# Between the chunk steps: the late work of the pair ahead first in each engine's order, and the time steps' transposes as two of the fills

## The chip, the cores and the metric

One Trainium2 chip; the program runs on all 8 of its cores, each on its own eighth of the batch, with no traffic between them. The metric is the device time of the slowest core in microseconds. A core's engines run side by side, each through its own instructions strictly in the order written: TensorE (PE; matmuls and transposes into the accumulator banks `ps`), VectorE (DVE), ScalarE (ACT), GpSimd (POOL) and SyncE (SP, which only starts transfers). They wait for one another by semaphores.

## The reference

```python
x = x + _L0_conv_ref(_gn(x), ...)            # a recurrence over 63 diagonals of the image
t = _to_tokens(x)                            # 1024 tokens of 64 channels for each image
t = t + _L1_attn_ref(_ln_t(t), ...)          # two state-space scans, forward and backward, summed
t = t + _L1_ffn_ref(_ln_t(t), ...)           # 8 experts, the best 2 of each token, weighted
...
def _mamba3(x, in_proj, conv_w, conv_b, A_log, dt_bias, D, norm_w, out_proj):
    z, xbc, dt = jnp.split(x @ in_proj, ...)
    xh, Bm, Cm = jnp.split(_silu(conv(xbc)), ...)
    dt = softplus(dt + dt_bias)              # the time steps
    y = _ssd(xh, dt, -exp(A_log), Bm, Cm) + xh * D
    yg = y * _silu(z)
    yn = yg * rsqrt(mean(yg * yg) + EPS) * norm_w
    return yn @ out_proj
```

Everything is float32 outside, and the images are 64x32x32, 64 of them.

## The kernel before

**Stages.** A core has 8 images. After the recurrence it takes them as four pairs, (0,0) to (3,0). For each pair two stages follow one another on every engine: `front`, which projects the tokens, applies the short convolution and prepares the scan's operands, and `chunks`, the scan itself in 8 steps of 128 tokens. What is left of a pair after its scan (output norm and projection, second layer norm, routing, experts) is its late work. The late work of pair n runs inside the `front` of pair n+1, which the code calls "ahead"; that of the last pair runs alone, in `late`. So there are four fronts, the first without late work and three with it.

**What sets the order.** Each engine's `front` loops over a step number j. At step j comes first fill j, then the front's own operations that the table `SCHED` puts at j (`OWN`), then the late operations that it puts at j (`LATE`); -1 stands ahead of fill 0. A fill is one accumulator bank filled by TensorE and emptied by one reader; four banks are used in turn, so fill j waits for the reader of fill j-4 (a `z` fill, whose two of a pair run at once, for that of j-3). The fills, in order, are 4 `bc` (L575), 8 `x` (L580, two matmuls each), 8 `z` (L583), 8 `e` (L587), 4 `bt` and 8 `xt` (both L591, four transposes each): 40. ScalarE reads all of them (`bc`, `x`, `z` at L1028, `e` at L1032, `bt` at L1034) but the `xt`, which VectorE multiplies by the time steps (L1415).

**The front's own chain.** Time steps and decays go through VectorE: two scans (`dt_scan`, L1368), two splits into bfloat16 parts (`split_0`, `split_1`, L1374 to L1379), `split_rows` (L1382), `to_end` (L1387, L1389) and, after ScalarE's exponential L1049 (`decay_end`), `dt_rows` (L1401). ScalarE makes `U` from the splits (L1042, `own_rows`), GpSimd makes `V` in eight operations (L1699). `turn_dt` (at step 26) turns the time steps by 8 transposes into two banks of their own, and ScalarE copies them to `ZT` (L1054).

**The late chain.** TensorE sums squares and projects out (L602); VectorE scales (L1428) and adds the two ways (L1433); TensorE turns the sum (`turn_sum`, L631); VectorE adds it to the residual (L1442), then the mean (L1321), the centring (L1327) and, after ScalarE's squares (L986), the variance (L1331); GpSimd takes the root (L1705, L1707); VectorE scales (L1346); TensorE turns the result (`turn_experts`, L525), ScalarE copies it (L1075), TensorE makes the routing logits (`route`, L648 and L649); VectorE selects in 21 small operations (`select`, L1466 to L1488); TensorE turns the shares (L658), ScalarE copies them (L1084), and then the experts run: in each of 8 steps TensorE spreads shares (L667), VectorE multiplies the inputs by them (L1499) and TensorE adds the experts' products (L683, with a base at L673 and L676). `chunks` starts, on TensorE at L838, when the last `xt` has been multiplied.

## Time and profile before

| | |
|---|---|
| median of 3 runs | 648.74 us (647.05 to 649.37) |
| the profiled execution's own time | 650.2 us |
| its span, on the slowest core (core 3) | 648.4 us |
| spans of the 8 cores | 644.4 to 648.4 us |
| TensorE busy with matmuls | 523.9 us (81%) |
| VectorE, ScalarE, GpSimd busy | 434.0, 332.3, 251.8 us |
| first front, without late work | about 143 to 190 us |
| three fronts with late work | from 243.2, 364.8 and 486.2 us |

Times below are microseconds from the start of the span on core 3, with the line of the kernel before. "PEclk" is the share of TensorE's full clock that was granted: 1.00 is 2.4 GHz, 0.50 is 1.2 GHz. A matmul in float32 shows as two rows.

### The profile page before, as it was taken

The numbers are of one execution on the slowest core, as the hardware profiler recorded it, in microseconds if no ns is written. First come the engines' busy times: TensorE is split into PE (matmuls) and PEld (weight loads), VectorE is DVE, ScalarE is ACT, GpSimd is POOL, SyncE is SP. The second block draws the span as 40 slices with busy tenths as digits, with TensorE's granted clock in tenths as the row PEclk, the third lists the DMA queues.
The fourth block names the chain that finished last, engine by engine and source line by source line (L and its number), as shares of the span: only waits on it lengthen the run. The fifth ranks groups of instructions, "written<-read, shape, count | busy, mean of one in ns | idle before, by whom it ended". The sixth has DMA issues, their size and how long they took to land.

```text
span 648.4 us, 19002 instructions; the slowest of 8 cores (644.4 to 648.4 us)
## 1 busy us (share of the span) xinstructions
PE 523.9 (81%) x8040; PEld 323.3 (50%) x8040; DVE 434.0 (67%) x894; ACT 332.3 (51%) x738; POOL 251.8 (39%) x349
## 2 busy tenths in 40 slices
PE   0059999728987879979898998998879979898477
PEld 0057776612356662445476533636762435486251
DVE  0647778635527975867778565876965868686774
ACT  0065555446474578582345885604578572257310
POOL 0114565300626860332377207107750332397000
PEclk9999999857876989989888898796889889899879
DMA  8300001110500100620110023201000620100021
GB/s 216 111 3 5 4 5 51 44 45 8 122 0 2 36 3 0 130 65 1 34 35 4 2 41 89 67 1 34 3 3 2 130 60 6 33 3 6 0 66 33
DMA packets 10574, 24.35 MB, mean 38 GB/s; under 512 B 2524, under 2 KB 5752, under 8 KB 9464
## 3 DMA queue, kind: packets, MB, share of 16 engines
q1 hardware_dynamic: 8952, 21.58, 13.7%
q10 hardware_dynamic: 1536, 1.55, 1.0%
q8 instruction: 63, 1.03, 0.6%
q14 instruction: 23, 0.19, 0.1%
HBM read 6.87 MB, written 3.67 MB: 16 GB/s over the span
## 4 chain that ended last, share of the span: by engine, by line
PE 55%; DVE 22%; ACT 12%; issue 5%; POOL 2%; ACTq 2%; DMA 1%; DVEq 0%; POOLq 0%
PE ps L476 9%; PE ps L580 8%; PE ps L858 5%; PE ps L873 5%; PE ps L602 4%; PE ps L683 3%; DVE sb_work L1620 3%; PE ps L575 3%; PE ps L525 3%; PE ps L882 2%; PE ps L667 2%; PE ps L591 2%; DVE sb_work L1327 2%; DVE sb_work L1415 2%; PE ps L557 1%
## 5 line engine op out<-in xcount | busy, mean ns | idle before, releaser
L1199 ACT ACTIVATE sb_work<-ps 128x512 f32<-128x512 f32 x128 | 71.4, 600 | 61.5 <-PE ps L845 61.4
L476 PE MATMUL ps<-sb_work 64*64 64x128 f32 (+31 forms) x2536 | 81.9, 266 | 4.6 <-issue 2.4
L1620 DVE TENSOR_TENSOR sb_work<-sb_work,ps 128x512 f32<-128x512 f32 x96 | 61.3, 682 | 34.4 <-ACT sb_work L1204 21.9
L1699 POOL TENSOR_TENSOR sb_work<-sb_work,sb_hdelta 128x512 bf16<-128x512 f32 x32 | 37.3, 1201 | 111.6 <-DVE sb_work L1382 111.6
L476 PEld LDWEIGHTS ps<-sb_work 64*64 64x64 f32 x2536 | 66.5, 140 | 14.9 <-DVE sb_work L1303 10.3
L1734 POOL TENSOR_TENSOR sb_work<-sb_work 128x256 f32<-128x256 f32 x64 | 48.5, 778 | 45.9 <-DVE sb_work L1415 45.9
L580 PE MATMUL ps<-sb_work,sb_wc 128*128 128x512 f32 x128 | 64.8, 662 | 0.0
L858 PE MATMUL ps<-sb_work 32*128 32x128 f32 x256 | 52.6, 332 | 6.7 <-DVE sb_work L1620 6.3
L1742 POOL TENSOR_TENSOR sb_work<-sb_work 128x512 f32<-128x512 f32 x32 | 40.8, 1276 | 39.8 <-ACT sb_work L1199 39.8
L1759 POOL TENSOR_TENSOR sb_work<-sb_work 128x256 f32<-128x256 f32 x64 | 46.7, 750 | 13.7 <-DVE sb_work L1638 13.6
L873 PE MATMUL ps<-sb_work 128*32 128x128 f32 x1024 | 43.4, 322 | 10.4 <-DVE sb_work L1638 8.9
L1681 POOL TENSOR_TENSOR sb_work<-sb_work 128x128 f32<-128x128 f32 (+30 forms) x62 | 24.6, 397 | 62.9 <-ACT sb_work L981 36.9
L858 PEld LDWEIGHTS ps<-sb_work 32*128 32x128 f32 x256 | 39.6, 216 | 18.7 <-PE ps L858 8.1
L580 PEld LDWEIGHTS ps<-sb_work,sb_wc 128*128 128x128 f32 x128 | 25.8, 208 | 35.7 <-issue 35.0
L1028 ACT ACTIVATE sb_work<-ps,sb_cols 128x512 f32<-128x512 f32 x48 | 31.5, 684 | 22.8 <-PE ps L580 21.4
L1309 DVE TENSOR_TENSOR ps<-ps,sb_work 64x128 f32<-64x128 f32 (+30 forms) x124 | 33.4, 269 | 13.9 <-ACT sb_work L981 9.5
L873 PEld LDWEIGHTS ps<-sb_work 128*32 128x32 f32 x1024 | 32.4, 128 | 18.9 <-DVE sb_work L1638 10.9
L1713 POOL TENSOR_TENSOR sb_work<-sb_work 128x1024 f32<-128x1024 f32 x8 | 18.7, 2357 | 54.5 <-DVE sb_work L1411 54.5
L1499 DVE TENSOR_TENSOR sb_work<-sb_work,ps 128x512 f32<-128x512 f32 x48 | 30.8, 684 | 11.2 <-PE ps L667 11.2
L525 PE MATMUL ps<-sb_ident,sb_work 128*128 128x128 f32 x120 | 24.8, 357 | 14.1 <-DVE sb_work L1346 10.4
L975 ACT ACTIVATE ps<-ps 128x128 f32<-128x128 f32 (+31 forms) x63 | 14.9, 236 | 40.4 <-PE ps L476 40.4
L1638 DVE SCALAR_TENSOR_TENSOR sb_work<-sb_work,sb_cols,ps 128x256 f32<-128x256 f32 x64 | 28.4, 477 | 9.9 <-PE ps L882 9.8
(218 smaller groups left out, 1088.3 us busy)
## 6 DMA issues: line engine op xcount, KB each, us to landing
sb_work<-sb_work SPq DMA_DIRECT2D x44, 256.0 KB, 4.7
sb_work<-t_scratch SPq DMA_DIRECT2D x3, 512.0 KB, 4.0
out<-sb_work SPq DMA_DIRECT2D x6, 256.0 KB, 3.1
sb_work<-in_x SPq DMA_DIRECT2D x4, 256.0 KB, 8.5
sb_work<-in_x ACTq DMA_DIRECT2D x4, 256.0 KB, 7.3
sb_work<-sb_work SPq DMA_DIRECT2D x8, 128.0 KB, 2.3
t_scratch<-sb_work SPq DMA_DIRECT2D x1, 768.0 KB, 4.8
sb_reset<-in_reset SPq DMA_DIRECT2D x1, 512.0 KB, 8.4
```

Source lines behind the costliest of these rows:

```text
L476: ins = mm(to(h), w[rows, m], rhs[rows], start=start, stop=stop, skip_group_check=True, tile_position=(C * h, C * (h ^ GATE_AT[g][2])))
L525: t = nc.tensor.transpose(dst[:, Q * (k % KH):Q * (k % KH + 1)], src[:, Q * k:Q * k + Q], ident[:])
L580: ins = mm(o, wc[:, e, jj, 0:DI], xs[:, a:a + HALF], start=jj == 0, stop=jj == 1)
L858: ins = mm(ps[:, 4, Q * q:Q * q + Q], BCS[p0:p0 + 32, b, Q * c:Q * c + Q], C4[p0:p0 + 32, q, Q * c:Q * c + Q], start=True, stop=True, tile ...
L873: ins = mm(ps[hs, bank, ys], XDT[:, q, c, hs], LMS[k % 2][:, q, h, :], start=q % 2 == 0, stop=k == 0, skip_group_check=True, tile_position ...
L1199: do(LMS[k % 2][:, q, :, :], ps[:, q, :].rearrange("p (h t) -> p h t", h=HEADS), ACT.Exp, bias=0.0).then_inc(exp_done.sem, 1)
L1309: tt(ig[mine], gate(GATE_I, n, h, N), GG[par][other, 0:N], ALU.mult).then_inc(ig_done, 1)
L1620: tt(LM[:, q, :, :], LM[:, q, :, :], ps[:, 4, Q * q:Q * q + Q].unsqueeze(1).to_broadcast([P, HEADS, Q]), ALU.mult).then_inc(m_done.sem, 1)
L1699: tt(V[:, k, :, :], W2[:, Q * k:Q * k + Q].unsqueeze(1).to_broadcast([P, HEADS, Q]), hdelta[:].unsqueeze(2).to_broadcast([P, HEADS, Q]), A ...
L1734: tt(hv(XDEC[:, k % 2, 2 * e:2 * e + 2, :]), hv(XDT[:, 2 * e:2 * e + 2, c, :]), ZT[:, c, 2 * e:2 * e + 2, HEADS:2 * HEADS].unsqueeze(3).to ...
L1742: tt(LM, LM, GS[k % 2].unsqueeze(1).to_broadcast([P, HEADS, Q]), ALU.mult).then_inc(mp_done.sem, 1)
L1759: tt(SZ[:, qs, cs], SZ[:, qs, cs], XC[:, qs, cs], ALU.mult).then_inc(yg_done.sem, 1)
```

## The change

Two things are changed together. The numbers of `SCHED` are others, so the same operations stand elsewhere in each engine's order. And the transposes of the time steps are no longer an operation of their own with two banks of their own (`turn_dt`, `copy_dt`): they are two more fills, `zt`, between the `bt` and the `xt`, in the four banks that all fills share, so there are 42. With that go three waits: TensorE's for `x2_done` ahead of `turn_dt`, TensorE's for `zt_done` ahead of the experts, and ScalarE's for `u_done` ahead of the squares. GpSimd's root moves from behind the eight operations of `V` to ahead of them.

```diff
-    act_softplus=-1, act_square=-1, act_rms1=-1, act_rms0=2, act_u=8, act_norm_square=9, pool_root=8, dve_decayed_c=41,
+    act_softplus=-1, act_square=-1, act_rms1=-1, act_rms0=-1, act_u=16, act_norm_square=8, dve_decayed_c=41,
...
         fills += [("bt", b, u, 0) for b, u in both]
+        fills += [("zt", 0, u, 0) for u in range(NU)]
         fills += [("xt", b, u, e) for e in range(2) for b, u in both]
...
-                    src = BCS[:, b, us] if what == "bt" else XC[:, 2 * e + b, us]
+                    if what == "zt":
+                        await_(pe, z_step, t, 2)
+                    src = {"bt": BCS[:, b, us], "zt": Z[:, us], "xt": XC[:, 2 * e + b, us]}[what]
...
-            def turn_dt(t):
-
-                await_(pe, z_step, t, 2)
-                for k in range(NCH):
-                    turn(ps[:, 4 + k // KH, :], Z, k, z_T)
...
-                    if ahead is not None:
-                        await_(pe, zt_done, ahead, 2)
...
-            def own_turn(t, before):
-                if before is not None:
-                    await_(pe, x2_done, before, 2)
-                turn_dt(t)
...
+                elif what == "zt":
+                    do(ZT[:, KH * u:KH * u + KH, :, :], o.rearrange("p (k q r) -> p k q r", k=KH, q=NST)[:, :, :, 0:8],
+                       ACT.Copy).then_inc(zt_done.sem, 1)
...
-            def norm_square_late(t, ahead):
-                if ahead is not None:
-                    await_(act, u_done, ahead, 1)
-                norm_square(t, 1)
...
             def front(t, before, _):
+
+                if before is not None:
+                    norm_root(before)
                 decay_rows(t, before)
-                if before is not None and SCHED["pool_root"] >= NCH:
-                    norm_root(before)
                 decayed_c(t)
```

The order moves at three places that matter below. The lines of the changed kernel are 10 to 20 lower than those of the same operations before.

The first is TensorE in a front with late work, from fill 0 on. Before (`bc` L575, sums of squares L602 with `sb_ones_di`, projections L602 with `sb_wout`, `x` L580, `turn_sum` L631, `z` L583):

```order
L575 MATMUL ps<-sb_work,sb_wc 64x512 x8
L602 MATMUL ps<-sb_work,sb_ones_di 64x512 x4
L575 MATMUL ps<-sb_work,sb_wc 64x512 x4
L602 MATMUL ps<-sb_work,sb_ones_di 64x512 x4
L602 MATMUL ps<-sb_work,sb_wout 64x512 x4
L575 MATMUL ps<-sb_work,sb_wc 64x512 x4
L580 MATMUL ps<-sb_work,sb_wc 128x512 x2
L602 MATMUL ps<-sb_work,sb_wout 64x512 x4
L580 MATMUL ps<-sb_work,sb_wc 128x512 x10
L631 MATMUL ps<-sb_ident,sb_work 128x128 x8
L580 MATMUL ps<-sb_work,sb_wc 128x512 x4
L583 MATMUL ps<-sb_work,sb_wz 128x512 x8
```

Now the same place (`bc` L576, L599 for L602, `x` L581, `turn_sum` L628, `z` L584, `turn_experts` L526):

```order
L576 MATMUL ps<-sb_work,sb_wc 64x512 x8
L599 MATMUL ps<-sb_work,sb_ones_di 64x512 x4
L576 MATMUL ps<-sb_work,sb_wc 64x512 x4
L599 MATMUL ps<-sb_work,sb_ones_di 64x512 x4
L576 MATMUL ps<-sb_work,sb_wc 64x512 x4
L599 MATMUL ps<-sb_work,sb_wout 64x512 x8
L581 MATMUL ps<-sb_work,sb_wc 128x512 x4
L628 MATMUL ps<-sb_ident,sb_work 128x128 x8
L581 MATMUL ps<-sb_work,sb_wc 128x512 x12
L584 MATMUL ps<-sb_work,sb_wz 128x512 x6
L526 MATMUL ps<-sb_ident,sb_work 128x128 x8
L584 MATMUL ps<-sb_work,sb_wz 128x512 x2
```

`turn_sum` has moved ahead of four `x` fills (8 matmuls), and `turn_experts` from behind the `z` fills to ahead of their last pair.

The second is ScalarE at the end of the `x` fills and over the `z` fills. Before (L1028 reads `x` with `sb_cols` and `z` without, `U` L1042, late squares L986, the late copies to the experts' input L1075, a table load L1048, `decay_end` L1049):

```order
L1042 ACTIVATE sb_work<-sb_work,sb_ucol 128x1024
L1028 ACTIVATE sb_work<-ps,sb_cols 128x512
L986 ACTIVATE sb_work<-sb_work 128x1024
L1028 ACTIVATE sb_work<-ps,sb_cols 128x512 x2
L1028 ACTIVATE sb_work<-ps 128x512 x7
L1075 ACTIVATE sb_work<-ps 128x512 x2
L1028 ACTIVATE sb_work<-ps 128x512
L1048 ACT_TABLE_LOAD
L1049 ACTIVATE sb_work<-sb_work 128x1024
```

Now (L1015 for L1028, squares L973, `U` L1032, copies L1059):

```order
L973 ACTIVATE sb_work<-sb_work 128x1024
L1015 ACTIVATE sb_work<-ps,sb_cols 128x512 x3
L1015 ACTIVATE sb_work<-ps 128x512 x5
L1032 ACTIVATE sb_work<-sb_work,sb_ucol 128x1024
L1015 ACTIVATE sb_work<-ps 128x512
L1059 ACTIVATE sb_work<-ps 128x512 x2
L1015 ACTIVATE sb_work<-ps 128x512 x2
L1018 ACT_TABLE_LOAD
```

The squares are ahead of three `x` readers instead of behind them; `U` has moved from the `x` fills to just ahead of the last reader before the two copies.

The third is TensorE from the end of the `e` fills to the experts' first product. Before (`turn_dt` L525, `e` L587, `bt` and `xt` L591, shares L658, L667, L673, L676, L683):

```order
L525 MATMUL ps<-sb_ident,sb_work 128x128 x8
L587 MATMUL ps<-sb_work,sb_sele 128x512
L591 MATMUL ps<-sb_ident,sb_work 128x128 x32
L658 MATMUL ps<-sb_ident_bf,sb_shares 32x128 x32
L667 MATMUL ps<-sb_work,sb_share_of 128x512 x2
L673 MATMUL ps<-sb_work,sb_bpart 128x512 x3
L676 MATMUL ps<-sb_ident,sb_work 128x128 x4
L667 MATMUL ps<-sb_work,sb_share_of 128x512 x2
L683 MATMUL ps<-sb_work,sb_expert 64x512 x2
```

Now (`e` L588, the fills `bt`, `zt`, `xt` L594, shares L655, L664, L670, L673, L680):

```order
L588 MATMUL ps<-sb_work,sb_sele 128x512 x7
L594 MATMUL ps<-sb_ident,sb_work 128x128 x16
L655 MATMUL ps<-sb_ident_bf,sb_shares 32x128 x32
L594 MATMUL ps<-sb_ident,sb_work 128x128 x8
L664 MATMUL ps<-sb_work,sb_share_of 128x512 x2
L670 MATMUL ps<-sb_work,sb_bpart 128x512 x3
L673 MATMUL ps<-sb_ident,sb_work 128x128 x4
L664 MATMUL ps<-sb_work,sb_share_of 128x512 x2
L680 MATMUL ps<-sb_work,sb_expert 64x512 x2
L594 MATMUL ps<-sb_ident,sb_work 128x128 x4
```

Ahead of the shares only the 16 `bt` transposes are left of 40; the 8 `zt` stand between the shares and the experts, and the first `xt` fill behind the experts' first product, from where four of the eight follow one by one among the experts' steps; two more stand ahead of the last product and two behind it. On VectorE `dt_rows` has moved from ahead of `select` to behind it, the second scan from ahead of `sum_out` to behind it, and the splits from ahead of the residual's addition to between the variance and its scaling.

## Rows read from the trace of the kernel before

**Rows 1.** The page's first line.

```profile
span 648.4 us, 19002 instructions; the slowest of 8 cores (644.4 to 648.4 us)
```

**Rows 2.** Stretches of fronts with late work: length, busy PE PEld DVE ACT POOL, PEclk, DMA.

```profile
243.20:314.40 71.20, 66.36 (x332) 30.05 (x333) 49.73 (x78) 40.27 (x62) 18.33 (x14) 0.94 0.20 45
364.80:437.70 72.90, 68.69 (x338) 31.16 (x334) 51.04 (x80) 41.11 (x64) 18.36 (x14) 0.91 0.20 44
```

**Rows 3.** Timeline, TensorE, front from 364.8: start, length, line, shape, count [idle before].

```profile
383.23 9.63 PE L580 MATMUL ps<-sb_work,sb_wc 128*128 128x512 f32 x20
392.69 1.23 PE L631 MATMUL ps<-sb_ident,sb_work 128*128 128x128 f32 x8
...
398.05 1.34 PE L583 MATMUL ps<-sb_work,sb_wz 64*128 64x512 f32 x4
400.60 3.71 PE L583 MATMUL ps<-sb_work,sb_wz 64*128 64x512 f32 x12 [1.21 <-ACT sb_work L1028]
...
409.50 2.64 PE L587 MATMUL ps<-sb_work,sb_sele 128*128 128x512 bf16 x5
...
414.07 4.41 PE L591 MATMUL ps<-sb_ident,sb_work 128*128 128x128 f32 x32
...
420.01 0.61 PE L667 MATMUL ps<-sb_work,sb_share_of 128*128 128x512 bf16 x2 [0.97 <-ACT sb_work L1084]
...
434.50 1.97 PE L591 MATMUL ps<-sb_ident,sb_work 128*128 128x128 f32 x16
...
437.74 0.28 PE L838 MATMUL ps<-sb_mask,sb_ident_bf 32*32 32x128 bf16 x16 [0.26 <-DVE sb_work L1415]
```

**Rows 4.** Timeline, VectorE, the same front.

```profile
379.11 4.59 DVE L1368 TENSOR_TENSOR_SCAN sb_work<-sb_reset,sb_work 64x1024 f32<-64x1024 f32 x2
...
384.94 1.28 DVE L1433 TENSOR_TENSOR sb_work<-sb_work 128x512 f32<-128x512 f32 x2
386.14 0.69 DVE L1374 CAST sb_work<-sb_work 128x1024 bf16<-128x1024 f32 x1
...
390.24 0.81 DVE L1382 TENSOR_SCALAR sb_work<-sb_work,sb_cols 128x1024 f32<-128x1024 f32 x1
393.49 1.29 DVE L1442 TENSOR_TENSOR sb_work<-sb_work,ps 128x512 f32<-128x512 f32 x2 [2.44 <-PE ps L631]
...
396.28 1.96 DVE L1327 TENSOR_TENSOR sb_work<-sb_work 128x1024 f32<-128x1024 f32 x1
...
404.04 1.23 DVE L1346 SCALAR_TENSOR_TENSOR sb_work<-sb_work 128x1024 f32<-128x1024 f32 x1 [3.40 <-POOL sb_work L1707]
...
410.06 1.28 DVE L1401 SCALAR_TENSOR_TENSOR sb_work<-sb_work,sb_cols 128x1024 f32<-128x1024 f32 x1 [1.62 <-ACT sb_work L1049]
411.26 0.28 DVE L1466 TENSOR_REDUCE sb_work<-ps 128x16 f32<-128x128 f32 x1
...
417.58 0.23 DVE L1486 CAST sb_shares<-sb_work 128x128 bf16<-128x128 f32 x1
```

**Rows 5.** Timeline, ScalarE, the same front.

```profile
391.38 1.23 ACT L1042 ACTIVATE sb_work<-sb_work,sb_ucol 128x1024 bf16<-128x1024 f32 x1
...
400.44 1.08 ACT L1028 ACTIVATE sb_work<-ps 128x512 f32<-128x512 f32 x2
...
406.01 1.09 ACT L1075 ACTIVATE sb_work<-ps 128x512 f32<-128x512 f32 x2 [1.08 <-PE ps L525]
```

**Rows 6.** Timeline, GpSimd, the same front.

```profile
391.13 9.01 POOL L1699 TENSOR_TENSOR sb_work<-sb_work,sb_hdelta 128x512 bf16<-128x512 f32 x8 [24.62 <-DVE sb_work L1382]
```

**Rows 7.** The chain that ended last: the first pair's centring at 135 us.

```profile
135.25 1.23 DVE sb_work L1327
```

**Rows 8.** Stretches: length, busy PE PEld DVE ACT POOL, PEclk, DMA share, GB/s.

```profile
403.60:408.70 5.10, 3.89 (x34) 2.57 (x30) 4.33 (x4) 3.71 (x7) 0.41 (x1) 1.00 0.11 23
408.80:415.50 6.70, 6.65 (x28) 4.57 (x27) 5.00 (x15) 6.03 (x14) 0.00 (x0) 0.50 0.60 141
...
443.00:453.10 10.10, 10.10 (x181) 8.43 (x183) 5.08 (x10) 5.28 (x11) 6.71 (x9) 0.50 0.01 3
```

More of the change, by code:

```diff
@@ L44 @@
 SCHED = dict(
[L45 to L50 removed]
+    pe_square1=1, pe_square0=2, pe_project1=3, pe_project0=3, pe_turn_sum=5, pe_turn_experts=17, pe_route=20,
+    act_softplus=-1, act_square=-1, act_rms1=-1, act_rms0=-1, act_u=16, act_norm_square=8, dve_decayed_c=41,
+    act_copy_normed=17, act_decay_end=23, act_route=22,
+    dve_dt_sum=0, dve_dt_scan0=2, dve_dt_scan1=4, dve_split0=7, dve_split1=7, dve_split_rows=9, dve_to_end=9,
+    dve_dt_rows=11, dve_scale1=1, dve_scale0=3, dve_sum=3, dve_add=5, dve_centre=5, dve_var=6, dve_scale=8, dve_select=10,
+    pe_shares=31, act_shares=31, act_out=41, ex8=39, ex0=33, ex1=33, ex2=34, ex3=35, ex4=36, ex5=37, ex6=37, ex7=37,
     c_mean=10, c_centre=11, c_var=15, c_root=17, c_scale=19, c_residual0=5, c_residual1=9, c_square0=22, c_square1=30, c_square=13, c_spread0=25, c_spread1=29,
@@ L274, in build @@
         u_done = signal("u_done", 1)
-        dec_done, z_step, z_T, zt_done = signal("dec_done", 1), signal("z_step", 2), signal("z_T", 2), signal("zt_done", 2)
+        dec_done, z_step, zt_done = signal("dec_done", 1), signal("z_step", 2), signal("zt_done", 2)
         v_done = signal("v_done", NCH)
-        fill_mm = signal("fill_mm", 40)
+        fill_mm = signal("fill_mm", 42)
         silu_done = signal("silu_done", 20)
@@ L339, in build @@
         XT0, E0 = NF - 8, len(both) + len(xf) + len(zf)
-        readers = {"bc": silu_done, "x": silu_done, "z": silu_done, "e": e_done, "bt": bt_done, "xt": xdt_done}
+        readers = {"bc": silu_done, "x": silu_done, "z": silu_done, "e": e_done, "bt": bt_done, "zt": zt_done, "xt": xdt_done}
         read_by = [(readers[f[0]], 1 + sum(readers[g[0]] is readers[f[0]] for g in fills[:j])) for j, f in enumerate(fills)]
@@ L724, in front @@
                         fill(t, j)
-                    for f in OWN.get(j, ()):
-                        f(t, before)
                     if before is not None:
@@ L1049, in decay_end @@
                 do(A3, A3, ACT.Exp, bias=0.0).then_inc(dec_done.sem, 1)
-            def copy_dt(t):
-                for v in range(2):
-                    await_(act, z_T, t, v + 1)
-                    do(ZT[:, KH * v:KH * v + KH, :, :],
-                       ps[:, 4 + v, :].rearrange("p (k q r) -> p k q r", k=KH, q=NST)[:, :, :, 0:8], ACT.Copy).then_inc(zt_done.sem, 1)
             def square_y(t, m):
@@ L1099, in copy_out_late @@
                 copy_out(t)
-            OWN = placed(("act_softplus", lambda t, before: softplus_log(t)), ("act_u", own_rows), ("act_decay_end", lambda t, before: decay_end(t)),
-                         ("act_copy_dt", lambda t, before: copy_dt(t)))
+            OWN = placed(("act_softplus", lambda t, before: softplus_log(t)), ("act_u", own_rows), ("act_decay_end", lambda t, before: decay_end(t)))
             LATE = placed(("act_square", lambda t, ahead: square_y(t, 2)), ("act_square", lambda t, ahead: square_y(t, 3)),
                           ("act_rms1", lambda t, ahead: rms_root(t, 1, ahead)), ("act_rms0", lambda t, ahead: rms_root(t, 0, ahead)),
-                          ("act_norm_square", norm_square_late),
+                          ("act_norm_square", lambda t, ahead: norm_square(t, 1)),
                           ("act_copy_normed", lambda t, ahead: copy_normed(t)), ("act_route", lambda t, ahead: route(t)),
@@ L1696, in decay_rows @@
                 for k in range(NCH):
-                    if before is not None and k == SCHED["pool_root"]:
-                        norm_root(before)
                     tt(V[:, k, :, :], W2[:, Q * k:Q * k + Q].unsqueeze(1).to_broadcast([P, HEADS, Q]),
@@ L1715, in front @@
             def front(t, before, _):
+                if before is not None:
+                    norm_root(before)
                 decay_rows(t, before)
-                if before is not None and SCHED["pool_root"] >= NCH:
-                    norm_root(before)
                 decayed_c(t)
```

6 lines of the change are left out of this document (removed).

## The prediction

> **What bounds the kernel now.** I read the page first, then the granted clock and the busy times by stretches, then the timelines of one front with late work, engine by engine. The span is 648.4 us [rows 1]. The change touches the four fronts and nothing between them. Three of the fronts carry late work, and one of them takes 71 to 73 us, in which TensorE is busy for 66 to 69 [rows 2]. The reader is to see there that no front can lose much by waiting less on TensorE: 4 to 5 us are idle in each. I work through the front from 364.80; the others have the same pattern.
>
> In it TensorE runs the fills without a gap from 383.23 and only then turns the late sum (392.69) [rows 3]. From there one chain of late work sets the pace: addition 393.49, centring, root, scaling 404.04, the experts' input copied by 407.10, routing until 409.50, `select` 411.26 to 417.81, shares, first spread 420.01 [rows 3 to 5]. Then TensorE works through the experts until the scan starts at 437.74. So the question is how much earlier the first spread comes, and what the experts' stretch then holds.
>
> **The change, part by part.** Each time is that of the changed kernel in the same front, beside that of before.
>
> *The late sum.* Twenty rows of `x` are five fills and take 9.63, so 1.93 each [rows 3]. Four of them no longer stand ahead of `turn_sum`: 392.69 - 4 x 1.93 = 385.0. VectorE's sum, at 384.94 before, has the second scan (half of 4.59, 2.3) behind it now, but its first scaling comes one `bc` fill later (between nothing and an `x` fill's 1.93; I take 1.8, since both are full-width fills): 384.4, done 1.28 later at 385.7 [rows 4]. TensorE waits some 0.5 and is done by about 386.2, against 393.9: **7.4 to 7.7 us earlier**.
>
> *The norm.* The addition waits for that second scan: 385.7 + 2.3 = 388.0 against 393.49, so 5.5 earlier. From it to the scaling were 10.55 [rows 4]. Of these 0.73 go: the centring took 1.96 while GpSimd made `V` and 1.23 where it did not [rows 4, 6, 7], and `V` now comes later. About 0.7 come back, for the squares stand behind the reader of fill 8. Between variance and scaling VectorE now has the splits, 390.24 - 386.14 = 4.1, beside GpSimd's root, 3.4: another 0.7 [rows 4]. Scaling at about 399.2, done 400.4: 4.8 earlier.
>
> For this overlap the Trainium skill has a rule that speaks against the change (SBUF — State Buffer, section SBUF: two separate sides): VectorE and GpSimd share one pair of ports as an exclusive lock, and whoever comes second waits for the other's whole instruction. The centring's 0.73 agrees with it; the root beside VectorE is in no row. By it the splits would follow the root, the scaling would come 3.4 later, and of that some 0.4 a front would be felt, 1.2 in all.
>
> *The turn for the experts.* TensorE gets to the `z` fills at about 398.2 as before, for the same work stands ahead. Three pairs of `z` at 3.71 / 3 = 1.24, without the wait of 1.21 [rows 3] (it ended when ScalarE had done the squares, which are done earlier now), and with 0.2 from pair to pair for the readers, end at 402.2; only then comes `turn_experts`. ScalarE reads a `z` fill in 0.54 (1.08 for two); behind the reader of fill 16, at about 402.9, stand `U` with 1.23, the reader of fill 17 and only then the two copies with 1.09 [rows 5]: 402.9 + 1.23 + 0.54 + 1.09 = 405.75, against 407.10. **The lead is 1.35.** The rest of it is lost to TensorE's and ScalarE's own order.
>
> *Selection.* Routing takes 409.50 - 407.10 = 2.4, so `select` can begin at 408.2. Before, it also waited for `dt_rows`, which ended at 411.34 behind a wait of 1.62 for ScalarE [rows 4]; that now comes behind it. Lead: 3.05. Against it stands `V`: eight operations of 9.01 in all, 1.13 each [rows 6], which start behind `split_rows` at about 401.2 instead of 391.13 and run to about 410.4, beside the beginning of `select`. What a small operation loses to `V` no row shows. Bounds: nothing, or two whole operations of `V`, 2.3. I take 1.2, between the two, as the centring lost 0.73 in one meeting. Lead: 1.85.
>
> *Shares and time steps.* Before, 420.01 - 417.81 = 2.2 lay between `select` and the first spread [rows 3, 4]. Now `dt_rows` (1.28) and two `zt` fills (1.97 for four fills [rows 3], so 0.49 each) stand there, beside the shares' copies: 2.35 with the hand-over. Lead: 1.7.
>
> *The experts.* From the first spread to the scan were 17.73, with four `xt` fills in it [rows 3]. Now it holds all eight. Four more are 1.97 on TensorE, and I put 0.2 for the last one, which VectorE multiplies after the last product: 19.9. Bounds: nothing (hidden in TensorE's waits), or 2.4. The lead of 1.7 turns into **0.45 later**.
>
> *The clock.* From 403.60 to 408.70 TensorE was busy for 3.89 of 5.10 us at 1.00; in the next 6.7 us the granted clock was 0.50 although it was busy throughout; behind another quiet start of a scan it stayed 0.50 for 10.1 [rows 8]. Before, such a stretch fell on work that waits for others anyway, and the 32 transposes at 414.07 [rows 3] stand at its end. Now 24 transposes have gone from there, the quiet part goes on to the first spread at about 418.3, and the lower level can reach into `zt` and the experts. Bounds: nothing, or half of 10.1, 5.05. I take the two `zt` fills once more, 0.98, nearer to the 6.7 row, which from 409 would end before the spread. **0.98 later.**
>
> The Trainium skill says of this (TensorE: Matmul & The Clock Gate, section HAM oscillation — how this bites in real kernels) that matmuls that start behind a wait start cold, and do so at every turn of the loop. The trace agrees with 0.50 behind each quiet stretch; taken strictly it is the third rival below.
>
> *At nothing.* The three waits taken away waited for nothing long: `U` was done at 392.61, the squares came after the centring's end at 398.24 [rows 4, 5]. ScalarE loads fewer tables, as its roots are no longer split by the `bc` readers, but TensorE ran the fills there without a gap [rows 3]. The transfers are the same, in the same order on SP. If TensorE did wait there, it would be for one reader's 0.54.
>
> *The first front* has no late work. `U` moves behind the `z` readers, where ScalarE is waited for: between nothing and its 1.23; I take 0.4, as TensorE has its own transposes there.
>
> **Sum.** 3 x (0.45 + 0.98) + 0.4 = 4.7 us more. The profiled execution took 650.2, 1.8 beside its span, which stay; the median of the runs, 648.74, lies 1.5 under it, and the sum goes on the median: **653.4 us**.
>
> **Rivals.**
> *Faster.* The four `xt` fills cost nothing, for TensorE does them while it waits for VectorE's scaling, and being busier it keeps its clock: the lead of 1.7 stays. 3 x 1.7 - 0.4 = 4.7 less: 644.0. For it: spreads and scaling take turns on two banks. Against it: TensorE's idle time in a front is 4 to 5 us, and ahead of the scan just 0.26. It decides for faster from 1.2 kept in each front.
> *No change to speak of.* Everything as above, but the clock is back before the experts: 3 x 0.45 + 0.4 = 1.75 more, 650.5. If the new order did nothing at all, 648.7. For it: the 6.7 row.
> *Much slower.* The level of 0.50 covers 10.1 us of the experts in each front: 3 x (0.45 + 5.05) + 0.4 = 16.9 more, 665.6. For it: the scan's start, busy for all of 10.1 at 0.50. Against it: the experts' matmuls are larger than the scan's.
>
> **Chances.** Forecast 0.42, faster 0.22, no change 0.28, much slower 0.08. Runs of this kernel differ by 2.3 us, so 0.5%, 3.2 us, is about what can be told from no change. The forecast's own range is 651 to 659. Over all: 643.5 to 661 for 8 in 10. Faster by over 0.5%: 0.22; within: 0.31, with the forecast's lower end; slower: 0.47.
>
> **What would show it.** Right: `turn_sum` some 7 us earlier in each front, the copies of the experts' input 1 to 2 earlier, `select` 2 to 4 earlier, the first spread 1 to 3 earlier, the scan's start not earlier, and a PEclk under 1.00 in the first microseconds of the experts. Wrong: an experts' stretch of less than 19 us, a PEclk of 1.00 from `zt` on, or copies that come 4 us earlier because ScalarE is not behind. It would miss altogether if the time between the fronts changed.

## The result, and the profile after

The changed kernel takes 662.09 us (660.83 to 662.68, 4 runs) against 649.06 (647.05 to 649.51) of the kernel before in the same runs: a ratio of 1.0204, 95% interval 1.0177 to 1.0232, or 13.0 us more. The forecast was 4.7 us more, and the range ended at 661. The sign was right and the size was not.

The profiled execution took 661.6 us. Its first line, answering to [rows 1]:

```profile
span 659.8 us, 18992 instructions; the slowest of 8 cores (649.0 to 659.8 us)
```

The cores lie 10.8 us apart, against 4.0 before (over all executions on record 9.2 against 6.4 on average), and the shortest span is about the longest of before. The view of the cores (span, mean granted clock of TensorE) shows what goes with it:

```profile
core 2: 652.6 us, clock 0.898
core 3: 659.8 us, clock 0.876
...
core 7: 649.0 us, clock 0.905
```

All run the same program, and the lower a core's clock, the longer its span. Since the metric is the slowest core, I give means over the 8 cores as well, worked out from each core's trace of the profiled execution (three fronts with late work, the first two scans behind them):

| us, mean of 8 cores | before | after |
|---|---|---|
| `select`, begin to end | 6.5 | 9.4 |
| end of `select` to the first spread | 2.0 | 3.2 |
| first spread to the scan | 17.7 | 21.8 |
| a whole front with late work | 72.9 | 75.2 |
| a scan behind such a front | 48.5 | 48.3 |
| the first front, and the scan behind it | 47.0, 46.7 | 47.2, 48.5 |
| span | 646.3 | 655.4 |

Between these two executions the mean core loses 9.1: 3 x 2.3 = 6.9 in the fronts with late work, 1.8 in the first scan, some 0.4 elsewhere. That is too little, for the profiled execution before is itself not an even one. On core 3 the granted clock was 0.81 for 15.1 us in each of its four fronts, while TensorE did the dense fills; the columns are those of [rows 8]:

```profile
388.50:403.50 15.00, 13.68 (x39) 5.77 (x39) 8.34 (x9) 7.91 (x12) 11.69 (x10) 0.81 0.46 103
```

Such stretches add up to 28 to 60 us on each core there, and no other trace of this case has one. The fronts with late work come out no longer for it: `select` begins 46.6 from the front's start, as in two later kernels with the same order up to there and none of these stretches. The first front does: it takes 44.3 and 44.4 in the two later kernels that keep it as it was, so the change costs 2.8 there, not 0.2, and some 11.7 in all on the mean core. The other executions agree: the mean core's span is 643.4 over 58 of the kernel before (two in which one die ran slow are left out) and 655.9 over 4 of the changed kernel, 12.5 more; the slowest core's is 646.6 and 660.1, 13.5 more.

The same front as in [rows 3] begins at 369.00 on core 3 now, so times from a front's start are compared: these less 369.00, those less 364.80. TensorE's timeline:

```profile
389.14 1.26 PE L628 MATMUL ps<-sb_ident,sb_work 128*128 128x128 f32 x8
390.23 10.47 PE L581 MATMUL ps<-sb_work,sb_wc 128*128 128x512 f32 x24
400.63 1.99 PE L584 MATMUL ps<-sb_work,sb_wz 64*128 64x512 f32 x8
...
419.16 0.63 PE L655 MATMUL ps<-sb_ident_bf,sb_shares 128*32 128x128 bf16 x32 [2.17 <-DVE sb_shares L1464]
420.57 1.58 PE L594 MATMUL ps<-sb_ident,sb_work 128*128 128x128 f32 x8 [0.78 <-DVE sb_work L1379]
421.95 1.06 PE L664 MATMUL ps<-sb_work,sb_share_of 128*128 128x512 bf16 x2
422.80 1.49 PE L670 MATMUL ps<-sb_work,sb_bpart 128*128 128x512 bf16 x3
...
439.79 1.09 PE L594 MATMUL ps<-sb_ident,sb_work 128*128 128x128 f32 x8
440.81 1.08 PE L680 MATMUL ps<-sb_work,sb_expert 128*64 128x512 f32 x4
441.82 1.10 PE L594 MATMUL ps<-sb_ident,sb_work 128*128 128x128 f32 x8
443.86 0.28 PE L825 MATMUL ps<-sb_mask,sb_ident_bf 32*32 32x128 bf16 x16 [0.94 <-DVE sb_work L1393]
```

`turn_sum` comes 7.75 earlier than in [rows 3] (20.14 against 27.89 from the front's start). At the other end the last product is no longer the last thing ahead of the scan: two `xt` fills and a wait of 0.94 for VectorE stand behind it. VectorE, with [rows 4] beside it:

```profile
403.30 1.23 DVE L1324 SCALAR_TENSOR_TENSOR sb_work<-sb_work 128x1024 f32<-128x1024 f32 x1 [0.85 <-POOL sb_work L1683]
...
409.73 0.28 DVE L1444 TENSOR_REDUCE sb_work<-ps 128x16 f32<-128x128 f32 x1
410.04 0.29 DVE L1445 TENSOR_TENSOR sb_work<-ps,sb_work 128x128 f32<-128x128 f32 x1
...
411.21 0.69 DVE L1448 TENSOR_TENSOR sb_work<-sb_work 128x128 f32<-128x128 f32 x1
411.93 1.01 DVE L1449 SCALAR_TENSOR_TENSOR sb_work<-sb_work 128x128 f32<-128x128 f32 x1
412.98 0.28 DVE L1450 TENSOR_REDUCE sb_work<-sb_work 128x16 f32<-128x128 f32 x1
...
416.12 0.29 DVE L1455 TENSOR_TENSOR sb_work<-sb_work 128x128 f32<-128x128 f32 x1
...
418.88 0.23 DVE L1464 CAST sb_shares<-sb_work 128x128 bf16<-128x128 f32 x1
419.14 1.28 DVE L1379 SCALAR_TENSOR_TENSOR sb_work<-sb_work,sb_cols 128x1024 f32<-128x1024 f32 x1
```

`select` begins 5.7 earlier from the front's start (40.7 against 46.5), but its operations with two inputs from `sb_work` take 0.69 and 1.01 until 416.1 and 0.29 from then on. GpSimd's timeline, answering to [rows 6], says what ended there:

```profile
399.27 3.91 POOL L1683 TENSOR_TENSOR sb_work<-sb_work,sb_half 128x16 f32<-128x16 f32 x1
405.33 10.61 POOL L1675 TENSOR_TENSOR sb_work<-sb_work,sb_hdelta 128x512 bf16<-128x512 f32 x8 [2.14 <-DVE sb_work L1360]
```

`V` runs to 415.94, and it too takes longer than the 9.01 of [rows 6]. ScalarE, answering to [rows 5]:

```profile
404.59 1.23 ACT L1032 ACTIVATE sb_work<-sb_work,sb_ucol 128x1024 bf16<-128x1024 f32 x1
405.72 0.59 ACT L1015 ACTIVATE sb_work<-ps 128x512 f32<-128x512 f32 x1
406.20 1.09 ACT L1059 ACTIVATE sb_work<-ps 128x512 f32<-128x512 f32 x2
```

And the stretches, with the columns of [rows 8], from the end of `select` to the scan's first steps:

```profile
417.60:421.00 3.40, 1.06 (x36) 0.92 (x37) 2.62 (x7) 1.08 (x2) 0.00 (x0) 0.99 0.01 2
421.00:424.40 3.40, 3.40 (x13) 2.12 (x12) 1.29 (x2) 0.56 (x2) 0.00 (x0) 0.50 0.00 0
...
443.80:448.30 4.50, 2.02 (x44) 1.41 (x44) 4.49 (x6) 2.34 (x5) 3.86 (x3) 1.00 0.41 107
448.30:458.50 10.20, 10.16 (x143) 8.30 (x146) 4.83 (x10) 5.26 (x11) 6.40 (x9) 0.50 0.01 2
```

TensorE is busy for 1.06 of 3.40 us around the shares, and then at 1.2 GHz over `zt`, the first spreads and the base. Behind the scan's start it is at 0.50 for 10.20, as it was for 10.1 before [rows 8].

### The profile page after: what moved, and what is told of

Its sections match the earlier page's. It is cut to its first block, busy times and chain, and to the rows that moved or that the text cites. A ratio compares the mean times of both kernels' runs of the same rounds, so it can differ in the third digit from the quotient of the medians.

```text
span 659.8 us, 18992 instructions; the slowest of 8 cores (649.0 to 659.8 us)
## 1 busy us (share of the span) xinstructions
PE 530.1 (80%) x8040; PEld 329.6 (50%) x8040; DVE 441.3 (67%) x894; ACT 321.1 (49%) x729; POOL 260.4 (39%) x349
## 4 chain that ended last, share of the span: by engine, by line
PE 52%; DVE 26%; ACT 10%; issue 5%; POOL 3%; ACTq 2%; DMA 1%; DVEq 0%; POOLq 0%
PE ps L477 9%; PE ps L860 5%; PE ps L845 5%; PE ps L581 4%; PE ps L594 3%; PE ps L680 3%; PE ps L599 3%; PE ps L869 3%; PE ps L576 3%; DVE sb_work L1598 3%; PE ps L526 2%; PE ps L664 2%; POOL sb_work L1683 2%; PE ps L832 2%; DVE sb_work L1365 1%
## 5 line engine op out<-in xcount | busy, mean ns | idle before, releaser
L1711 POOL TENSOR_TENSOR sb_work<-sb_work 128x256 f32<-128x256 f32 x64 | 48.5, 778 | 40.2 <-DVE sb_work L1393 40.2
L845 PE MATMUL ps<-sb_work 32*128 32x128 f32 x256 | 55.1, 345 | 6.0 <-DVE sb_work L1598 5.7
L1675 POOL TENSOR_TENSOR sb_work<-sb_work,sb_hdelta 128x512 bf16<-128x512 f32 x32 | 42.1, 1348 | 43.8 <-DVE sb_work L1360 43.8
L581 PE MATMUL ps<-sb_work,sb_wc 128*128 128x512 f32 x128 | 56.5, 595 | 0.0
L860 PE MATMUL ps<-sb_work 128*32 128x128 f32 x1024 | 46.0, 336 | 9.2 <-DVE sb_work L1616 8.6
L1736 POOL TENSOR_TENSOR sb_work<-sb_work 128x256 f32<-128x256 f32 x64 | 46.6, 748 | 14.3 <-DVE sb_work L1616 14.2
L845 PEld LDWEIGHTS ps<-sb_work 32*128 32x128 f32 x256 | 41.4, 226 | 18.4 <-PE ps L845 8.4
L1015 ACT ACTIVATE sb_work<-ps,sb_cols 128x512 f32<-128x512 f32 x48 | 31.8, 688 | 37.0 <-PE ps L581 35.7
L860 PEld LDWEIGHTS ps<-sb_work 128*32 128x32 f32 x1024 | 34.3, 134 | 18.1 <-DVE sb_work L1616 10.5
L1287 DVE TENSOR_TENSOR ps<-ps,sb_work 64x128 f32<-64x128 f32 (+30 forms) x124 | 33.4, 269 | 14.5 <-ACT sb_work L968 10.3
L594 PEld LDWEIGHTS ps<-sb_ident,sb_work 128*128 128x128 f32 x224 | 29.5, 162 | 23.4 <-issue 15.0
L594 PE MATMUL ps<-sb_ident,sb_work 128*128 128x128 f32 x224 | 36.6, 318 | 5.6 <-ACT sb_work L1019 3.3
L581 PEld LDWEIGHTS ps<-sb_work,sb_wc 128*128 128x128 f32 x128 | 23.6, 189 | 30.6 <-issue 27.4
```

The costliest lines, as they stand in the source:

```text
L581: ins = mm(o, wc[:, e, jj, 0:DI], xs[:, a:a + HALF], start=jj == 0, stop=jj == 1)
L594: ins = nc.tensor.transpose(o[:, Q * k:Q * k + Q], src[:, Q * k:Q * k + Q], ident[:])
L845: ins = mm(ps[:, 4, Q * q:Q * q + Q], BCS[p0:p0 + 32, b, Q * c:Q * c + Q], C4[p0:p0 + 32, q, Q * c:Q * c + Q], start=True, stop=True, tile ...
L860: ins = mm(ps[hs, bank, ys], XDT[:, q, c, hs], LMS[k % 2][:, q, h, :], start=q % 2 == 0, stop=k == 0, skip_group_check=True, tile_position ...
L1287: tt(ig[mine], gate(GATE_I, n, h, N), GG[par][other, 0:N], ALU.mult).then_inc(ig_done, 1)
L1675: tt(V[:, k, :, :], W2[:, Q * k:Q * k + Q].unsqueeze(1).to_broadcast([P, HEADS, Q]), hdelta[:].unsqueeze(2).to_broadcast([P, HEADS, Q]), A ...
```

## The experiments

Three theories. **A**: the `xt` fills, moved to among the experts' steps and behind the last product, make that stretch longer. **B**: the new order leaves TensorE quiet around the selection, and the lower clock behind it is what costs. **C**: GpSimd's `V`, which now runs beside `select`, slows it, and the late chain waits for that. Each ratio is to the kernel before, in runs shared with it; the change alone stands at 1.0204.

**V behind the selection.**

```diff
                     await_(pool, seg_mm, before, NST * NCH)
+                    await_(pool, sel_step, before, sel_step.per)
                 for k in range(NCH):
```

> The changed kernel with one wait more: GpSimd starts V only when the selection has ended. Theory C (the selection is slowed by V beside it): it takes 6.6 us again instead of 9.3, and what VectorE then loses beside V falls on scalings that TensorE has time to wait for; 2 to 2.7 less in each of three fronts, so 654 to 656. Theory A or B: the lead gained is lost again among the experts, 659 to 663. Against all three, if V beside the experts' scalings costs as much as beside the selection: 661 to 664, with the stretch from the first spread to the scan at 24 or more.

Measured: 647.93 us, ratio 0.9998 (0.9977 to 1.0019). One wait more takes back as much as the change had lost, and more than C itself had expected. VectorE's timeline on core 3, in the same front:

```profile
404.19 0.29 DVE L1448 TENSOR_TENSOR sb_work<-sb_work 128x128 f32<-128x128 f32 x1
404.51 0.29 DVE L1449 SCALAR_TENSOR_TENSOR sb_work<-sb_work 128x128 f32<-128x128 f32 x1
...
409.49 1.28 DVE L1379 SCALAR_TENSOR_TENSOR sb_work<-sb_work,sb_cols 128x1024 f32<-128x1024 f32 x1
412.30 1.29 DVE L1477 TENSOR_TENSOR sb_work<-sb_work,ps 128x512 f32<-128x512 f32 x2 [1.53 <-PE ps L664]
```

GpSimd's, the same front:

```profile
409.62 9.03 POOL L1676 TENSOR_TENSOR sb_work<-sb_work,sb_hdelta 128x512 bf16<-128x512 f32 x8 [13.07 <-DVE sb_shares L1464]
```

And TensorE's, behind the shares:

```profile
410.92 1.06 PE L594 MATMUL ps<-sb_ident,sb_work 128*128 128x128 f32 x8 [0.78 <-DVE sb_work L1379]
411.82 0.59 PE L664 MATMUL ps<-sb_work,sb_share_of 128*128 128x512 bf16 x2
412.25 0.81 PE L670 MATMUL ps<-sb_work,sb_bpart 128*128 128x512 bf16 x3
```

The two operations of 0.69 and 1.01 take 0.29 each, and `select` 6.6 in all. `V` costs 9.03 beside the experts, and the scalings beside it, which read one input from `ps`, take 1.29 for two, as they do without it. The selection's shorter wait also leaves TensorE less quiet: `zt`, spreads and base take 1.06, 0.59 and 0.81 here, not 1.58, 1.06 and 1.49. Each front takes 70.7, 4.5 less than with the change alone and 2.2 less than before. So the 2.8 of the selection draw 1.5 more behind them, and 0.2 lie ahead. What else the change lost is still there: the first front takes 47.0 (44.3 and 44.4 undisturbed) and the first scan 49.1 (46.7 before), and these two take most of the 6.6 that the other fronts gain. The mean core takes 642.1 over the executions on record, 1.3 under before. In the profiled one the slowest core, with a clock of 0.883, takes 646.1, while cores at 0.914 to 0.917 take 638 to 639.

**V beside the selection, in the kernel before.** The suspected cause put in where it was not.

```diff
-    act_softplus=-1, act_square=-1, act_rms1=-1, act_rms0=2, act_u=8, act_norm_square=9, pool_root=8, dve_decayed_c=41,
+    act_softplus=-1, act_square=-1, act_rms1=-1, act_rms0=2, act_u=8, act_norm_square=9, pool_root=0, dve_decayed_c=41,
...
                         norm_root(before)
+                        await_(pool, sel_step, before, 1)
```

> The kernel before with one thing of the change put into it: GpSimd takes the root first and starts V only when the selection has begun, so that V runs beside it. Theory C (V beside the selection slows it, and the late work waits for that): the selection takes 9 to 10 us instead of 6.5, the first spread comes 2.5 to 3.5 later in each of three fronts, and with more quiet time for TensorE the clock adds to it: 656 to 661. Theory A or B (what matters is the xt fills' and the time steps' new place): 648 to 651, as V moves from one place where TensorE does not wait for it to another.

Measured: 666.66 us, ratio 1.0292 (1.0266 to 1.0318), which is 19.6 more and above what C expected. VectorE's timeline on core 0:

```profile
416.18 0.28 DVE L1466 TENSOR_REDUCE sb_work<-ps 128x16 f32<-128x128 f32 x1
...
418.82 1.01 DVE L1471 SCALAR_TENSOR_TENSOR sb_work<-sb_work 128x128 f32<-128x128 f32 x1
...
427.20 0.23 DVE L1486 CAST sb_shares<-sb_work 128x128 bf16<-128x128 f32 x1
```

GpSimd's, beside it:

```profile
416.55 8.37 POOL L1700 TENSOR_TENSOR sb_work<-sb_work,sb_hdelta 128x512 bf16<-128x512 f32 x8 [7.61 <-DVE sb_work L1466]
```

All of `V` beside `select` makes it 11.2 long instead of 6.5, and a front 78.0 instead of 72.9. These 5.1 are 4.7 for the selection and 2.1 for the experts' stretch (19.8 against 17.7; on this core the clock was 0.50 from 427.0 to 433.8, over its beginning), less 1.7 that the late chain gains with the root ahead of `V`. C holds in both directions, at 2.9 us for nearly five operations of `V` beside the selection and 4.7 for eight: 0.6 each.

**The xt fills as before.** Four ahead of the experts, four behind the scalings.

```diff
-    pe_shares=31, act_shares=31, act_out=41, ex8=39, ex0=33, ex1=33, ex2=34, ex3=35, ex4=36, ex5=37, ex6=37, ex7=37,
+    pe_shares=31, act_shares=31, act_out=43, ex8=42, ex0=37, ex1=37, ex2=37, ex3=37, ex4=37, ex5=37, ex6=37, ex7=37,
```

> The changed kernel, but the first four xt fills stand ahead of the experts again and the other four behind all scalings and ahead of the last product, as in the kernel before. Theory A (the experts lose by the xt fills that were put between their steps and behind the last product): the stretch from the first spread to the scan falls from 21.9 to 22.8 us to about 18, the first spread comes up to 2.0 later because of the four fills ahead of it; net 2 to 2.5 us less in each of three fronts, so 654.5 to 656. Theory B (a lower clock behind the quiet time around the selection slows whatever stands there): the work is the same and only changes places, 660 to 663, with the granted clock at 0.50 over the fills instead of the first spreads. Theory C (VectorE's selection is slowed beside GpSimd's V): no change, 660 to 663, with the selection still at 9.3.

Measured: 655.54 us, ratio 1.0087 (1.0053 to 1.0122), within A's range, but not by A's sum. The stretch falls to 17.9 and the first spread comes 2.8 later behind the selection (6.0 against 3.2), so 1.1 is kept on the mean core in each front, where A had 2 to 2.5; with V still beside it, `select` takes 9.4. The scans behind these fronts are 0.5 shorter, the first 0.6 longer. What made up the rest of the time is not shown.

**The same with V behind the selection.** Both edits together.

> GpSimd's V behind the selection, and the xt fills placed as in the kernel before (four ahead of the experts, four behind the scalings). Theory A (the xt fills among the experts cost by themselves): the stretch from the end of the selection to the scan falls from 23.6 us to about 22, as it did by 2.2 with V in its old place; 1.5 to 2 us less in each of three fronts, 642 to 644. Theory B (what the xt fills cost was the lower clock, which is gone there on most cores once V is away): 646.5 to 649, as with V behind the selection alone.

Measured: 643.43 us, ratio 0.9915 (0.9886 to 0.9944). Within A's range: the fronts are 69.5, 1.2 less than with V alone, so A's price is there without V beside the selection too, somewhat smaller than expected.

**Two xt fills ahead of zt.** V behind the selection; the fills in another order, and the experts' steps behind them.

```diff
-        fills += [("zt", 0, u, 0) for u in range(NU)]
-        fills += [("xt", b, u, e) for e in range(2) for b, u in both]
+        xtf = [("xt", b, u, e) for e in range(2) for b, u in both]
+        fills += xtf[:2] + [("zt", 0, u, 0) for u in range(NU)] + xtf[2:]
...
+    pe_shares=33, act_shares=31, act_out=43, ex8=42, ex0=35, ex1=35, ex2=36, ex3=37, ex4=38, ex5=39, ex6=40, ex7=41,
```

> GpSimd's V behind the selection, two xt fills ahead of the zt fills (and of the shares), where TensorE waits for the selection, and the other six one by one ahead of the experts' steps 2 to 7, so that none stands behind the last product. Theory A: about 1.0 us goes from the stretch behind the selection and 1.7 from its end (2.0 from the last product to the scan become 0.3); 2 to 2.7 in each of three fronts, 640 to 643. Theory B: 645 to 649, as the gain is given back at the scan's start.

Measured: 638.45 us, ratio 0.9841 (0.9823 to 0.9858), better than either expected. TensorE on core 6:

```profile
405.59 2.99 PE L594 MATMUL ps<-sb_ident,sb_work 128*128 128x128 f32 x24 [1.04 <-ACT sb_work L1019]
408.51 0.63 PE L655 MATMUL ps<-sb_ident_bf,sb_shares 128*32 128x128 bf16 x32
...
429.40 1.08 PE L680 MATMUL ps<-sb_work,sb_expert 128*64 128x512 f32 x4 [0.54 <-DVE sb_work L1477]
430.41 0.28 PE L825 MATMUL ps<-sb_mask,sb_ident_bf 32*32 32x128 bf16 x16
```

No `xt` stands behind the last product and the masks follow at once. The fronts are 69.4 (1.3 less than with V alone, where 2 to 2.7 were expected); the other gain lies in the first scan, 46.0 against 49.1, and in the slowest core, now 1.8 above the mean core instead of 5.0.

**A busy TensorE around the shares.** Ten products that nobody reads.

```diff
+            def warm(n):
+                for k in range(n):
+                    mm(ps[:, 4, :], sele[:, k % 4, :], U[:, 0:HALF], start=True, stop=True)
...
-                          ("pe_shares", lambda t, ahead: turn_shares(t)),
+                          ("pe_shares", lambda t, ahead: warm(6)), ("pe_shares", lambda t, ahead: turn_shares(t)), ("pe_shares", lambda t, ahead: warm(4)),
```

> The changed kernel with ten bfloat16 products of 128x512 more on TensorE in each front with late work, into a bank that nobody reads: six ahead of the shares' turn, where it waits for the selection, and four behind it, where it waits for the time steps. Theory B (a lower clock behind the quiet time): the granted clock is 1.00 over the time steps' transposes, the first spreads and the base; they take 1.0, 0.6 and 0.8 us instead of 1.6, 1.1 and 1.5, and the stretch that follows is 1.5 to 2.5 shorter, so 655 to 658. Theory A: the stretch stays above 21 us, 660 to 662. If the ten products delay the shares, 662 to 665.

Measured: 655.14 us, ratio 1.0099 (1.0068 to 1.0130): B's forecast, from more work. Core 3's stretches from the shares on:

```profile
414.40:416.80 2.40, 2.33 (x45) 1.70 (x46) 1.30 (x2) 1.33 (x3) 0.00 (x0) 1.00 0.00 0
416.80:437.50 20.70, 19.55 (x107) 8.83 (x104) 15.45 (x27) 1.50 (x4) 4.69 (x2) 1.00 0.01 4
```

The clock stays at 1.00, the first spread comes 0.5 sooner behind the selection (2.7 against 3.2) and the stretch is 1.1 shorter: 1.6 in each front. The 20.7 that is left, at a clock of 1.00, is 3.0 above before, and that part is A's.

**The same with V behind the selection.**

> GpSimd's V behind the selection, and ten idle bfloat16 products on TensorE around the shares' turn. Theory B: on most cores the granted clock was already 1.00 there, but on the slowest core it was 0.50 for 6.8 us ahead of the selection's end; no more than 0.5 a front to be had, 645 to 648. If the products only stand in the way of the shares: 648 to 650. Theory A says nothing of it: 647 to 649.

Measured: 652.79 us, ratio 1.0056 (1.0034 to 1.0078), by the ratios 3.8 worse than without the products, and beyond each bound expected. TensorE on core 1, in a front that starts at 367.2 and whose `select` ends at 414.3:

```profile
413.45 1.46 PE L652 MATMUL ps<-sb_work,sb_sele 128*128 128x512 bf16 x6
414.84 0.63 PE L659 MATMUL ps<-sb_ident_bf,sb_shares 128*32 128x128 bf16 x32
```

The six products end 0.6 behind the selection, and where the clock is 0.50 more than that: the first spread then comes 4.2 to 4.9 behind it, not 2.9. The fronts are 1.4 longer and the scans behind them 1.1. Once the wait is short there is little to fill, and the filling costs.

**A busy TensorE at the scan's start.** V behind the selection, and eleven such products: four ahead of the first masks, seven behind the first scores.

```diff
+            def warm_scan(t, n):
+                await_(pe, dt_step, t, 2)
+                await_(pe, dt_act, t, 2)
+                for k in range(n):
+                    mm(ps[:, 5, :], sele[:, k % 4, :], U[:, 0:HALF], start=True, stop=True)
...
+                warm_scan(t, 4)
                 await_(pe, xdt_done, t, 8)
...
                 scores(t, 0, 1)
+                warm_scan(t, 7)
                 masks(t, 1)
```

> GpSimd's V behind the selection, and eleven idle bfloat16 products on TensorE at the start of each scan: four ahead of its first masks, seven behind its first scores, where it waits for ScalarE. Theory B: the granted clock of 0.50 that begins 3 to 4 us behind the scan's first masks on every core (6.8 to 13.7 us long) is gone or halved; by 0.17 us of span for each microsecond at 0.50 (the slope over the 8 cores) 4 stretches of 7 to 10 us are 4 to 7 us, so 641 to 644. If the scan's own later steps are what lowers the clock: 648 to 651, as the products cost up to 0.5 a scan.

Measured: 638.35 us, ratio 0.9843 (0.9811 to 0.9875), better than B's range. Two stretches of core 2 from the first masks on:

```profile
428.60:432.00 3.40, 3.31 (x35) 1.87 (x35) 3.40 (x4) 2.12 (x5) 3.08 (x2) 1.00 0.54 140
432.00:442.30 10.30, 8.82 (x247) 7.09 (x247) 7.56 (x15) 5.42 (x13) 8.27 (x10) 1.00 0.01 3
```

The 10.30 us behind the start hold 247 matmuls at 1.00; in the changed kernel 10.20 us held 143 at 0.50. The scans take 45.4 against 47.5, the first 45.3 against 49.1.

**The same products in the kernel before**, nothing else changed:

> The kernel before with the eleven idle products at the start of each scan and nothing else. If the lower clock at the scan's start was there before as well as after (0.50 for 6.8 to 10.3 us in each scan of before): 5 to 8 us less, 641 to 644. If it is the changed order that makes TensorE quiet there: 647.5 to 650.

Measured: 641.84 us, ratio 0.9901 (0.9868 to 0.9935). **And in the changed kernel:**

> The changed kernel with the same eleven idle products at the start of each scan, V and the xt fills left where the change put them. If the scans' share of the loss is the clock: the stretches at 0.50 behind the first masks (13.7 us on the slowest core, 10.2 before) go, and with them 8 to 10 us: 652 to 654; the fronts' stretches stay as they were, 21.5 to 22.8 us from the first spread to the scan. If the lower clock only moves on to a later step: 658 to 662.

Measured: 649.45 us, ratio 1.0024 (1.0006 to 1.0042), in the same runs. So TensorE was at the lower clock behind the scan's start before the change too, and filling the wait takes off 6.0 there. In the changed kernel the same products take off some 12 (1.0204 to 1.0024), more than expected. The Trainium skill (TensorE: Matmul & The Clock Gate, section HAM oscillation — how this bites in real kernels) tells of a kernel whose wait in each turn of its loop is long enough that every next turn starts cold. These runs agree, for with the wait filled the 0.50 directly behind it is gone, though 6.8 to 10.2 us at 0.50 come later in each of the first three scans (core 0 of the changed kernel). With the scans kept busy in both, the change costs 649.45 - 641.84 = 7.6 instead of 13.0: some 5.4 of the loss hang on the clock behind the scans' starts. Of what stays on the mean core, 4.6 lie in the three fronts with late work (75.0 against 73.4 each) and 2.5 in the first front (46.8 against 44.3).

**The zt fills alone.** The kernel before with the structural half of the change and the old order.

```diff
-    pe_shares=35, act_shares=33, act_out=41, ex8=40, ex0=35, ex1=35, ex2=35, ex3=35, ex4=35, ex5=35, ex6=35, ex7=35,
+    pe_shares=37, act_shares=35, act_out=43, ex8=42, ex0=37, ex1=37, ex2=37, ex3=37, ex4=37, ex5=37, ex6=37, ex7=37,
...
+        fills += [("zt", 0, u, 0) for u in range(NU)]
```

> The kernel before with only one half of the change: the time steps' transposes are two fills between bt and xt, the order is otherwise the old one. If the loss comes from the new order (A or C): 648 to 650.5, as VectorE has the time steps ready ahead of the selection. If it comes from the transposes' new place itself, in a quiet time and ahead of the experts (B): two fills of 0.5 to 0.8 us in each of three fronts and a lower clock behind them, 651 to 655.

Measured: 650.29 us, ratio 1.0038 (1.0016 to 1.0060). Selection, hand-over and experts' stretch are those of before (6.5, 2.0, 17.7), the fronts 73.0. So the order carries the loss. The fills' 0.4% lie in no stage of a front with late work; on the mean core the first front takes 45.3 and the first scan 47.7, 0.9 to 1.0 more than undisturbed in the old order.

**The three edits that gained, together**: V behind the selection, two `xt` ahead of `zt`, seven idle products behind the first scores.

> The three edits that gained, together: V behind the selection, two xt fills ahead of the zt fills and none behind the last product, and seven idle products on TensorE behind the scan's first scores. If the parts are separate: the reordering's 9.5 and the scan's 9.6 us both count from 647.9, 629 to 631. If they share the clock's part (the stretches at 0.50 were 97 us on the mean core with V alone and 80 with the reordering): 632 to 635.

Measured: 630.11 us, ratio 0.9722 (0.9684 to 0.9760), 17.7 us faster than the kernel before. By the ratios the reordering alone gave 1.6% over V alone, the products 1.6%, and both 2.8%: most of their sum. Fronts of 69.3, scans of 44.4, clocks of 0.934 to 0.945. The wait alone only brings the changed order level with the old one; with the `xt` fills placed anew as well it is the better one (0.9841), and so it is with idle products in both (0.9722, seven a scan, against 0.9901, eleven).

## Why the prediction was wrong, point by point

The forecast of 4.7 more was 3 x 1.43 in the fronts with late work and 0.4 in the first. On the mean core the three lost 6.8, the first front 2.8 where I had 0.4, and the first scan 1.8 where I had nothing: 11.4 of the 12.5. What failed is *the experts*, *selection*, *the first front* and the premise that nothing changes between the fronts.

*The late sum* and *the norm* came out as forecast. `turn_sum` is 7.75 earlier (7.4 to 7.7 foreseen), but some of that is luck: the 1.93 for an `x` fill comes from a row whose last 4.4 us ran at the clock of 0.81. At 1.00 a fill takes 10.47 / 6 = 1.74, four of them 7.0, and 7.0 is what lies between `turn_sum` in the new order (20.1) and in the old one without that stretch (27.1). The scaling ends 35.5 from the front's start against 40.5, 4.9 earlier (4.8). The splits beside the root kept their 0.69 and 1.29; it was the root that grew, 3.91 against 2.93, and VectorE waited 0.85 for it. The rule of the Trainium skill (SBUF — State Buffer, section SBUF: two separate sides), taken strictly, would have had the scaling 3.4 later; the measurement decides against that size here, though the root did pay.

*The turn for the experts* was too timid: the copies end 4.0 earlier, not 1.35. I let TensorE reach `z` at the old time and let the copies wait behind late readers. TensorE reached `z` 31.6 from the front's start, against 33.2, and did the first two pairs of `z` in 1.99, so 1.0 a pair and not 1.24. The clock of 0.81 lay over the rows that I took both from, 388.5 to 403.5: in the old order without it TensorE reaches `z` at 31.5.

*Selection* failed: "I take 1.2, between the two, as the centring lost 0.73 in one meeting", with two operations of `V` as the bound. It takes 2.9 longer on the mean core. The price for one operation of `V` was right (0.6, as in the runs above) and the number that it meets was not. `V` starts 36.3 from the front's start, as foreseen (36.4), but `select` begins 5.7 earlier instead of 3.05, and `V` beside it takes 10.61 instead of 9.01, so nearly five of the eight run beside it (415.94 - 409.73 = 6.2, at 1.33 each). The 5.7 end as 2.9: the two errors cancel in part, and the lead behind `select` is 1.1 more than forecast.

*Shares and time steps* and the first half of *the clock* came out as forecast: the hand-over is 1.2 longer (0.15 and 0.98 foreseen), of which 0.6 is `zt` at 1.2 GHz (1.58 against 0.98), in the row at 0.50 that starts at 421.00. The first spread is 1.8 earlier on the mean core; 1.7 less 0.98 stood in the sum.

*The experts* failed: "I put 0.2 for the last one, which VectorE multiplies after the last product", for 19.9 in all. It is 21.8. The clock is the smaller part, for at a clock of 1.00 the stretch still takes 21.2 (`V` behind the selection, core 3) and 20.7 (idle products around the shares). The order showed two fills behind the last product, and I priced one multiplication. From the start of the last product to the masks are 443.86 - 440.81 = 3.05, where a product alone has 1.08. With two of the eight fills ahead of `zt` and none behind the last product the stretch is 19.6. The bound of 2.4 for the whole was short as well (3.0 to 3.5 at full clock).

*Nothing between the fronts* failed: "It would miss altogether if the time between the fronts changed" did happen. The first scan is 1.8 longer on the mean core, with 20.9 us of it at 0.50 instead of 14.5. It is the clock, for kept busy it takes 45.4 in the changed kernel and 45.7 in the one before.

*The first front* failed: "I take 0.4, as TensorE has its own transposes there". It is 2.5 to 2.8. On ScalarE `U` and `decay_end` stand later there. With the scans kept busy in both (core 0), TensorE waits 4.0 us for ScalarE from the `z` fills to the transposes instead of 3.0, and the clock over the first front is 0.89 instead of 0.93. No run separates the two.

That *the sum was made on one core* matters less: the slowest core lost 13.5 over the executions on record, the mean core 12.5.

Of the rivals, *much slower* named one of the agents, the lower clock, but put all of it on the experts. In these fronts its cause was one step ahead: a selection that `V` makes longer, and TensorE quiet behind it.

*Left open.* Why the granted clock was 0.81 in that one execution. And why, with V behind the selection, one core keeps a clock of 0.917 and another 0.883 through the same program.

## What to carry to other kernels

When an order is changed, look first at what will run beside the chain that was sped up: a lead of 5.7 us was half lost to another engine's work that nobody waited for. Move that work behind the chain's end, by one wait if need be, before judging the order. Keep account of where TensorE falls quiet, for that is paid behind the quiet stretch: here in a scan whose own operations nobody had changed. And look at the granted clock of every row that a sum is built on: 1.93 for a fill held for one execution alone.
